# Attention scores: three hi/lo products of a head pair stacked along the contraction rows

### What is the reference?

```python
q = (x @ Wq.T + bq).reshape(B, S, N_HEADS, D_K)     # N_HEADS = 16, D_K = 16
k = (x @ Wk.T + bk).reshape(B, S, N_HEADS, D_K)
scores = jnp.einsum('bqhd,bkhd->bhqk', q, k) * SCALE
scores = jnp.where(mask, scores, jnp.float32(-10000.0))
attn = jax.nn.softmax(scores, axis=-1) + jnp.float32(1e-09)
```

### Which lines change?

Q and K are no longer laid out by head from SBUF to SBUF. Their hi and lo parts are each written to a scratch in device memory (`q_rows`, `k_rows`, 512 KB each per group) and read back so that a pair of heads (32 rows) stands three times, one below the other, in 96 rows: for Q as hi, hi, lo and for K as hi, lo, hi. `k_st` holds a pair's two heads in two column blocks, each on its own rows, with zeros elsewhere. One matmul of 256 columns then gives both heads' scores with the three products added up; a quad takes two of these. All transfers are issued by SyncE: two writes and nine reads in a group, in place of eight copies.

```diff
-        kbd = sb("kbd", [P, 2, GS, KT, HT, SEQ], F32R)
+        q_st = sb("q_st", [P, PAIRS, GT], F32R)
+        k_st = sb("k_st", [P, PAIRS, 2, GT], F32R)
+        q_rows = nc.dram_tensor("q_rows", (2, KT, P, GT), F32, kind="Internal").ap()
+        k_rows = nc.dram_tensor("k_rows", (2, KT, P, GT), F32, kind="Internal").ap()
...
+                    if later(e):
+                        sp.wait_ge(st_ready, at(e - 1, STACK, STACK))
                     sp.wait_ge(k_ready, at(e, KT, KT))
+                    sp.dma_start(k_rows.rearrange("c t p n -> p (c t) n"),
+                                 kT.rearrange("p c t n -> p (c t) n")).then_inc(k_out, 16)
+                    sp.wait_ge(q_ready, at(e, KT, KT))
+                    sp.dma_start(q_rows.rearrange("c t p n -> p (c t) n"),
+                                 qT[:].bitcast(F32).rearrange("p c t n -> p (c t) n")).then_inc(q_out, 16)
+
                     if later(e):
                         sp.wait_ge(s_done, at(e - 1, STEPS, STEPS))
-                    for j in range(HT):
-                        sp.dma_start(kbd[DK * j:DK * j + DK, :, :, :, j, :].bitcast(F32).rearrange("p c s t n -> p (c s t) n"),
-                                     kT[DK * j:DK * j + DK].rearrange("p c s t n -> p (c s t) n")).then_inc(kbd_ready, 16)
+                    sp.wait_ge(k_out, at(e, 16, 16))
+                    for i, (_, part) in enumerate(TERMS):
+                        for b in range(2):
+                            r = 2 * DK * i + DK * b
+                            sp.dma_start(k_st[r:r + DK, :, b, :].bitcast(F32),
+                                         k_rows[part].rearrange("t (u b r) n -> b r (t u) n", b=2, r=DK)[b]).then_inc(st_ready, 16)
+                    sp.wait_ge(q_out, at(e, 16, 16))
+                    for i, (part, _) in enumerate(TERMS):
+                        r = 2 * DK * i
+                        sp.dma_start(q_st[r:r + 2 * DK].bitcast(F32),
+                                     q_rows[part].rearrange("t (u r) n -> r (t u) n", r=2 * DK)).then_inc(st_ready, 16)
...
                 if q == 0:
-                    pe.wait_ge(q_ready, at(a, KT, KT))
-                    pe.wait_ge(kbd_ready, at(a, KBD, KBD))
+                    pe.wait_ge(st_ready, at(a, STACK, STACK))
...
-                t, heads = c // 2, slice(c % 2 * 4, c % 2 * 4 + 4)
-                m = passes(b_s[q % 2][:], [x[:, t, SEQ * s:SEQ * s + SEQ] for x in qT],
-                           [kbd[:, part, s, t, heads, :].rearrange("p j n -> p (j n)") for part in range(2)], start=False)
+                for i in range(2):
+                    m = pe.matmul(b_s[q % 2][:, GT * i:GT * i + GT], q_st[:, 2 * c + i, SEQ * s:SEQ * s + SEQ],
+                                  k_st[:, 2 * c + i, :, SEQ * s:SEQ * s + SEQ], start=False, stop=(i == 1))
```

More of the change, by code:

```diff
@@ L39 @@
 TOP_K = 6
+PAIRS = HEADS // 2
+TERMS = ((0, 0), (0, 1), (1, 0))
 FS = 256
@@ L153, in build @@
         rs1, rs2, rs3 = (sb(n, [P, GS]) for n in ("rs1", "rs2", "rs3"))
-        zT, qT = pair("zT", [P, KT, GT]), pair("qT", [P, KT, GT])
-        kT = early_view(2, GS, KT, SEQ)
-        kbd = sb("kbd", [P, 2, GS, KT, HT, SEQ], F32R)
+        zT = pair("zT", [P, KT, GT])
+        qT = sb("qT", [P, 2, KT, GT], F32R)
+        kT = early_view(2, KT, GT)
+        q_st = sb("q_st", [P, PAIRS, GT], F32R)
+        k_st = sb("k_st", [P, PAIRS, 2, GT], F32R)
+        q_rows = nc.dram_tensor("q_rows", (2, KT, P, GT), F32, kind="Internal").ap()
+        k_rows = nc.dram_tensor("k_rows", (2, KT, P, GT), F32, kind="Internal").ap()
         v_s = late_view(GS, D)
@@ L207, in build @@
             "stats2", "mean2", "var2", "rstd2", "z_ready", "hb_ready"))
-        z_posed, zT_hi, zT_ready, k_done, k_hi, k_ready, kbd_ready = (sem(n) for n in (
-            "z_posed", "zT_hi", "zT_ready", "k_done", "k_hi", "k_ready", "kbd_ready"))
-        q_done, q_hi, q_ready = (sem(n) for n in ("q_done", "q_hi", "q_ready"))
+        z_posed, zT_hi, zT_ready, k_done, k_hi, k_ready, k_out, st_ready = (sem(n) for n in (
+            "z_posed", "zT_hi", "zT_ready", "k_done", "k_hi", "k_ready", "k_out", "st_ready"))
+        q_done, q_hi, q_ready, q_out = (sem(n) for n in ("q_done", "q_hi", "q_ready", "q_out"))
         v_done, v_ready, vpad_ready, vs_done, vs_ready = (sem(n) for n in (
@@ L227, in build @@
         ROUTE = 12
-        KBD = 16 * HT
+        STACK = 16 * 3 * len(TERMS)
         W_LOADS = 16 * 28
@@ L305, in _ @@
             pool.memset(p10[:, :, E + 1:E + 2], -2.0).then_inc(consts, 1)
-            pool.memset(kbd[:].bitcast(F32), 0.0).then_inc(consts, 1)
+            pool.memset(k_st[:].bitcast(F32), 0.0).then_inc(consts, 1)
+            pool.memset(q_st[:].bitcast(F32), 0.0).then_inc(consts, 1)
             pool.wait_ge(w_load, W_LOADS)
@@ L502, in step @@
                             if later(e):
-                                act.wait_ge(kbd_ready, at(e - 1, KBD, KBD))
+                                act.wait_ge(k_out, at(e - 1, 16, 16))
                             for kt in range(KT):
-                                act.activation(kT[:, 0, :, kt, :].bitcast(F32R),
-                                               b_s[1][:, GT * kt:GT * kt + GT].rearrange("p (s n) -> p s n", s=GS),
+                                act.activation(kT[:, 0, kt, :].bitcast(F32R), b_s[1][:, GT * kt:GT * kt + GT],
                                                ACT.Identity, bias=bk_s[:, kt:kt + 1]).then_inc(k_hi, 1)
@@ L519, in step @@
                             act.wait_ge(q_done, at(e, 1, 1))
+                            if later(e):
+                                act.wait_ge(q_out, at(e - 1, 16, 16))
                             for kt in range(KT):
-                                act.activation(qT[0][:, kt, :], b_s[0][:, GT * kt:GT * kt + GT], ACT.Identity,
+                                act.activation(qT[:, 0, kt, :], b_s[0][:, GT * kt:GT * kt + GT], ACT.Identity,
                                                bias=bq_s[:, kt:kt + 1]).then_inc(q_hi, 1)
@@ L584, in _ @@
             dve.wait_ge(range_step, 8)
-            dve.wait_ge(consts, 7)
+            dve.wait_ge(consts, 8)
             dve.wait_ge(cleared, 1)
@@ L739, in step @@
                             dve.wait_ge(k_hi, at(e, KT, KT))
-                            dve.scalar_tensor_tensor(kT[:, 1, :, kt, :].bitcast(F32R),
-                                                     b_s[1][:, GT * kt:GT * kt + GT].rearrange("p (s n) -> p s n", s=GS),
-                                                     bk_s[:, kt:kt + 1], kT[:, 0, :, kt, :],
+                            dve.scalar_tensor_tensor(kT[:, 1, kt, :].bitcast(F32R), b_s[1][:, GT * kt:GT * kt + GT],
+                                                     bk_s[:, kt:kt + 1], kT[:, 0, kt, :],
                                                      ALU.add, ALU.subtract).then_inc(k_ready, 1)
@@ L786, in step @@
                                 dve.wait_ge(q_hi, at(e, KT, KT))
-                                dve.scalar_tensor_tensor(qT[1][:, kt, :], b_s[0][:, GT * kt:GT * kt + GT],
-                                                         bq_s[:, kt:kt + 1], qT[0][:, kt, :].bitcast(F32),
+                                dve.scalar_tensor_tensor(qT[:, 1, kt, :], b_s[0][:, GT * kt:GT * kt + GT],
+                                                         bq_s[:, kt:kt + 1], qT[:, 0, kt, :].bitcast(F32),
                                                          ALU.add, ALU.subtract).then_inc(q_ready, 1)
@@ L835, in _ @@
             pe.wait_ge(w_lo, 4)
-            pe.wait_ge(consts, 7)
+            pe.wait_ge(consts, 8)
             def pose(x, dst):
```

### Where does the old version spend its time?

The page is one execution under the profiler, slowest core; times in us unless marked ns, Lnnn a source line. Parts: engine busy times, 40 slices in busy tenths (PEclk is TensorE's granted clock), DMA queues, the critical chain, the costliest instruction groups (busy, mean ns, idle before and its releaser), DMA issues.

```text
span 3467.7 us, 79516 instructions
## 1 busy us (share of the span) xinstructions
PE 3155.3 (91%) x25344; PEld 2726.1 (79%) x25344; DVE 2576.5 (74%) x5948; ACT 1796.8 (52%) x6982; POOL 1447.6 (42%) x1939
## 2 busy tenths in 40 slices
PE   0008999999999999999999999999999999999998
PEld 0006888888888888888888888888888888888887
DVE  8976777777777777777777777777777777777764
ACT  1004555555555555555555555555555555555553
POOL 3012444444444444444444444444444444444433
PEclk9999999999999999999999999999999999999999
DMA  8631011101110111011101110111011101110110
GB/s 295 239 134 25 20 23 26 23 20 23 25 24 20 23 26 23 20 23 26 23 20 23 26 24 20 23 25 24 20 23 24 25 20 23 23 26 20 23 20 10
DMA packets 115652, 130.11 MB, mean 38 GB/s; under 512 B 13404, under 2 KB 103660, under 8 KB 115204
## 3 DMA queue, kind: packets, MB, share of 16 engines
q1 hardware_dynamic: 99488, 101.84, 12.8%
q0 software_dynamic: 6144, 16.79, 1.7%
q10 hardware_dynamic: 9572, 5.91, 0.6%
HBM read 74.15 MB, written 16.78 MB: 26 GB/s over the span
## 4 chain that ended last, share of the span: by engine, by line
PE 90%; DVE 5%; issue 3%; DMA 1%; POOL 0%; ACT 0%; SPq 0%; DVEq 0%; POOLq 0%
PE b_g L848 11%; PE b_g L850 9%; PE b_g L849 8%; PE b_ct L896 8%; PE b_pt L881 6%; PE b_s L850 5%; PE b_s L849 5%; PE b_s L848 5%; PE b_y L848 4%; PE b_y L849 4%; PE b_y L850 4%; PE b_s L867 4%; DVE lows L561 3%; PE b_m L1017 2%; PE b_m L848 2%
## 5 line engine op out<-in xcount | busy, mean ns | idle before, releaser
L449 ACT ACTIVATE early<-b_s,nm 128x128 f32<-128x128 f32 x2048 | 723.4, 366 | 405.1 <-DVE nm L643 394.5
L368 POOL TENSOR_TENSOR hh_lo<-late,hh_hi 128x256 fp32r<-128x256 f32 x640 | 471.6, 737 | 740.1 <-ACT hh_hi L462 734.3
L848 PE MATMUL b_g<-z2T_hi,gu_w_hi 128*128 128x256 f32 x2560 | 773.1, 302 | 0.0
L850 PE MATMUL b_g<-z2T_hi,gu_w_lo 128*128 128x256 f32 x2560 | 715.9, 280 | 0.0
L849 PE MATMUL b_g<-z2T_lo,gu_w_hi 128*128 128x256 f32 x2560 | 714.6, 279 | 0.0
L364 POOL TENSOR_TENSOR late<-late 128x256 f32<-128x256 f32 x512 | 391.7, 765 | 697.3 <-ACT late L529 369.0
L687 DVE SCALAR_TENSOR_TENSOR late<-late,b_g 128x256 f32<-128x256 f32 x640 | 268.4, 419 | 422.4 <-ACT late L537 410.1
L848 PEld LDWEIGHTS b_g<-z2T_hi,gu_w_hi 128*128 128x128 f32 x2560 | 483.0, 189 | 87.8 <-issue 62.6
L849 PEld LDWEIGHTS b_g<-z2T_lo,gu_w_hi 128*128 128x128 f32 x2560 | 484.0, 189 | 0.0
L850 PEld LDWEIGHTS b_g<-z2T_hi,gu_w_lo 128*128 128x128 f32 x2560 | 483.3, 189 | 0.0
L643 DVE TENSOR_REDUCE nm<-b_s 128x4 f32<-128x512 f32 x512 | 351.2, 686 | 91.9 <-PE b_s L850 91.7
(11 more groups left out here) (147 smaller groups left out, 7154.8 us busy)
## 6 DMA issues: line engine op xcount, KB each, us to landing
early<-in_table SPq DMA_DIRECT2D x58, 866.5 KB, 4.3
kbd<-early SPq DMA_DIRECT2D x512, 64.0 KB, 2.5
out<-late SPq DMA_DIRECT2D x64, 256.0 KB, 2.1
late<-in_table,gi POOLq DMA_INDIRECT x128, 2.9
late<-in_down ACTq DMA_DIRECT2D x1, 1024.0 KB
late<-in_gate ACTq DMA_DIRECT2D x2, 512.0 KB
late<-in_up ACTq DMA_DIRECT2D x2, 512.0 KB
late<-in_wq ACTq DMA_DIRECT2D x1, 256.0 KB
```

The costliest lines, as they stand in the source:

```text
L368: pool.tensor_tensor(hh[1][:, u % HBUF, :], hw[:, u % 2, :], hh[0][:, u % HBUF, :].bitcast(F32), ALU.subtract).then_inc(h_lo, 1)
L449: act.activation(pr[:, q % PRS, j, :], b_s[q % 2][:, SEQ * j:SEQ * j + SEQ], ACT.Exp, bias=nm[:, q, j:j + 1], accum_out=sm[:, s, hd:hd + 1 ...
L848: pe.matmul(dst, lhs[0], rhs[0], start=start, stop=False, **kw)
L850: return pe.matmul(dst, lhs[1], rhs[0], start=False, stop=stop, **kw)
```

### How long did it take before?

| what | value |
|---|---|
| median of 3 runs | 3471.56 us (3467.59 to 3474.14) |
| span of the profiled execution (its own time is not listed apart; the fastest run took 3467.59 us) | 3467.7 us |
| TensorE matmuls busy (PE) | 3155.3 us, 91% |
| VectorE (DVE) busy | 2576.5 us, 74% |
| ScalarE (ACT) busy | 1796.8 us, 52% |
| GpSimd (POOL) busy | 1447.6 us, 42% |
| chain that ended last | PE 90%, DVE 5%, issue 3%, DMA 1% |
| `kbd<-early`, 64 KB each, issue to landing | 2.5 us; eight issues take 5.12 us on SyncE |
| `out<-late`, 256 KB each, issue to landing | 2.1 us |
| `early<-in_table`, 866.5 KB each, issue to landing | 4.3 us |
| PE idle before the mask matmul of the scores | 36.1 us in all 512 |
| granted clock from 271 to 273 us, after TensorE had been idle from about 265.7 us | 0.50 |

### Did it help?

New time over old: 1.127, so slower.

The kernel with the change took 3913.95 us (median of 4 runs, 3907.54 to 3917.15) against 3469.94 us before: a ratio of 1.127, 95% interval 1.1254 to 1.1286. It is slower by 444 us, 6.94 us for each of the 64 groups.

What follows compares the result with a forecast made beforehand. The prediction took TensorE to set the pace, at 90% of the span. From 3469.94 us, 270 us of added stall less 236 saved, plus unpriced upward risks, led to 3550 us, range 3410 to 3700.

Steps and rivals of the forecast that it cites:

- the price of the reads: Before the scores: 61 ns of an engine per 1 KB packet, 2.9 us each for reading K and Q.
- the stall: TensorE before the first scores waits some 4.8 us for transfers through device memory, about 4.2 more than it idled.
- The saving: In the scores: a quad takes 0.46 us instead of 0.92, eight times a group, about 236 us over 64 groups.
- such a limit, for ScalarE's exponentials: In the scores: exponentials that hold the shorter slots would push the time further up; no size given.
- The clock: On TensorE: the granted clock may drop after each pause and push the time further up; no size given.
- 270 us for the pause: Before the first scores: about 4.2 us more TensorE idling than before in each group, summed over the run.
- 45 us on top: Whole kernel, unpriced: dearer packets, exponentials that hold the shorter slots, and a clock that may drop after pauses.
- the time between Q's low part and the scores: Before the change, in three groups of four: only about 5.1 us, into which the write and reads must fit.

### Why was the prediction wrong?

The direction was right: I forecast slower, 3550 us in a range of 3410 to 3700. The measured 3914 us lies above it. The main cause of the slowdown is that TensorE now stands still for 8.4 us in each of the 64 groups, before the first scores, until Q's and K's rows have gone through device memory and come back: its wait for Q's read is 538.6 us in all, where the same place idled 36.1 us before. With the nine reads back left out, the pause was gone and the kernel took 3322 us, 592 us less.

**The step that failed is the price of the reads.** I took one price for every packet, 61 ns of a transfer engine, which the old copy of K had shown for packets of 512 bytes, carried it over to packets of 1 KB, and so put 2.0 us on Q's write, 2.9 on K's reads and 2.9 on Q's, with 2 us of latency: 9.9 us from Q's low part to the scores. The trace shows 13.5 us. Q's write went faster than that price, 512 KB at 342 GB/s, 1.5 us. K's reads, 768 KB, went at 125 GB/s, 6.3 us, and Q's, as many bytes in packets as large, at 205 GB/s, 3.8 us. With the 2 us of latency the sum is 13.6 us. In the forecast's own terms, a 1 KB packet cost an engine not 61 ns but some 49 in Q's write, 153 in K's reads and 91 in Q's (estimates: share times 16 engines over packets per us, as I had worked out the 61).

K's reads write to 16 partitions each and Q's to 32; when Q was read to 16 partitions at a time, with the same bytes and packets, its reads also fell to 129 to 144 GB/s and the kernel took 140 us more. With packets and bytes the same, the rate fell with the number of partitions that a read writes to. The old copy had shown this rate: it too wrote to 16 partitions, and its 101 GB/s at a DMA share of 0.75 make 135 GB/s at a full share (an estimate), where K's reads went at 125. A price per packet hid that.

The Trainium skill, page "SBUF — State Buffer", section "Door 1: The DMA port swizzle", says that a transfer's bandwidth depends on how many of the 16 ports of SBUF its partitions reach. Its table counts four ports for the first 16 partitions, with 104 GB/s measured on 1 MiB and an asymptote of about 109. For the first 32 it counts eight ports, 189 GB/s and about 218. The trace agrees for 32 partitions (205 GB/s); for 16 it shows somewhat more, 120 to 144. No run here shows the ports themselves.

**That the stall comes from transfers on the path was right**, and so was its order: Q's write, K's reads, then Q's reads. With K's reads alone left out the pause fell from 8.4 to 3.7 us and the kernel took 3590 us, so K, whose copy had been hidden before, now holds Q up. Nothing in the data asked for that order: in the pause shown, K's rows left for device memory at 1535.92 us and the stacks had been read for the last time by about 1526, but SyncE's program waits for Q's low part and writes Q first, and so issued K's reads only at 1542.46. Whether K's reads issued before that wait would have been out of Q's way, no run shows.

**The saving was too large.** I expected 236 us, eight quads of 0.46 us less in each group. A quad does cost 0.47 us in place of 0.92, but with the reads left out the kernel was only 149 us faster than before. From the start of one quad to the start of the next, three distances of eight gained the full amount, three less of it, and two, after the first quad and after the seventh, grew. With the reads left out TensorE waits for VectorE's copy of the transposed probabilities (12.3 us in all against 0.6) and for ScalarE's copy of the routing weights (11.6 against 0.8), 22 of the 87 us that are missing from the 236; what takes the rest stays open. I had named such a limit, for ScalarE's exponentials, but put no price on it.

**The clock was named and not priced.** The granted clock falls to 0.50, the lower of its two levels, in the pause, and TensorE's work after it starts at that level, for some 4.2 us on average. With 28 extra matmuls to fill the pause in 50 of the 64 groups the clock mostly stayed at 1.00 and the kernel took 72 us less, 1.45 us each; half speed over 4.2 us would cost 2.1 us if TensorE alone held that stretch.

Put together for a group: the pause (538.6 - 36.1) / 64 = 7.85 us more, the clock 1.45 (taken for all groups), the saving 149 / 64 = 2.32 less, in sum 6.98 us, against the measured 444 / 64 = 6.94.

My terms, 270 us for the pause less 236 saved, came to about 3505 us, and 45 us on top stood for all that I had named without a price. The pause cost 234 us more than its term, the saving fell short by 87, and the clock took 93: 414 us, close to the 408 between 3505 and 3914. A smaller slip went the other way: the time between Q's low part and the scores, which I put at 5.1 us, is 5.2 to 5.4 in the trace before, worth some 10 us in all.

### What carries over to other kernels?

A shorter matmul pays only if its operands still arrive in time: before moving an operand through device memory, add up every byte that goes between its producer and its first reader, and price each transfer, by its bytes, after one that writes to as many partitions. A copy that was hidden is no longer hidden when it is queued ahead of a transfer on the critical path. And a pause of TensorE costs more than its length when the clock falls in it, while a saving in a slot is worth only what the other engines in that slot leave of it.

### What did the runs show of the hardware?

- Reads of 1 KB packets from device memory to 16 partitions moved 120 to 144 GB/s and to 32 partitions 205 GB/s, with the DMA share above 1.0 in both; writes of 1 KB packets from 128 partitions to device memory reached 342 GB/s. A full DMA share therefore doesn't tell at what rate bytes move.
- After a pause of 8.4 us TensorE's first 6 us had a mean granted clock of 0.50 to 0.77 over 15 pauses, and 1.00 after ten of eleven pauses that were filled with matmuls. The filling gave back 1.45 us a group.
- 28 extra matmuls at the start of the loop's body were issued only after 5.16 us of idle time, where the same place idled 2.30 us before; in the other steps the filling met no such wait.
